# Second batch's query-key product and scores behind more first-batch work, GpSimd's outer normalization as add and multiply

## What was changed

The first batch's value tiles stay together, `pt` of the first batch and the first half of its `av` come ahead of the second batch's `qk`, and the second batch's scores come behind both its `loc` tiles, with `val` ahead of `pt`. The second batch's query and key rows are made at the step `loc` 0 of the second batch, where they were made at the last `pt` of the first. GpSimd's (x - mean) * rstd becomes (x + neg_mean) * rstd, and VectorE makes neg_mean in one more operation per batch.

```diff
--- before.py
+++ after.py
@@ -91,8 +91,8 @@
         loc, val, score, pt, av = ([tiles(kind, 0, b, n) for b in range(B)] for kind, n in
                                    (("loc", KD), ("val", NT), ("score", NT), ("pt", NT), ("av", KD)))
         return ([("qk", 0, 0, 0)] + down[:3] + score[0] + down[3:]
-                + loc[0] + t + val[0][:3] + [("qk", 0, 1, 0)] + val[0][3:] + pt[0]
-                + loc[1][:1] + av[0][:1] + score[1] + av[0][1:] + loc[1][1:] + pt[1] + val[1])
+                + loc[0] + t + val[0] + pt[0] + av[0][:1] + [("qk", 0, 1, 0)]
+                + loc[1][:1] + av[0][1:] + loc[1][1:] + score[1] + val[1] + pt[1])
 
     def outputs():
 
@@ -115,7 +115,7 @@
 ATT_SPLITS_AFTER = {("down", 0, 0, 1): (0,), ("down", 0, 0, 2): (1, 2), ("down", 0, 0, 3): (3,),
                     ("up", 0, 1, 1): (4,), ("up", 0, 1, 2): (5,), ("up", 0, 1, 3): (6,)}
 
-QK_ROWS_AFTER = {("down", 0, 1, 0): 0, ("pt", 0, 0, NT - 1): 1}
+QK_ROWS_AFTER = {("down", 0, 1, 0): 0, ("loc", 0, 1, 0): 1}
 
 
 def deferred(following):
@@ -250,6 +250,7 @@
         rstd = sb("rstd", [P, NS * NT])
         both = sb("both_norms", [P, B, 2, NT])
         minus_half = sb("minus_half", [P, NT])
+        neg_mean = sb("neg_mean", [P, B * NT])
         pos = sb("pos", [P, 6])
         soft = sb("soft_stats", [P, B * NT, 3])
 
@@ -271,6 +272,7 @@
         bn_done, mv_done, var_ready, rstd_ready = sem("bn_done"), sem("mv_done"), sem("var_ready"), sem("rstd_ready")
         outer_ready, outer_added, normed_ready = sem("outer_ready"), sem("outer_added"), sem("normed_ready")
         both_var_ready, both_ready = sem("both_var_ready"), sem("both_ready")
+        neg_mean_ready = sem("neg_mean_ready")
         affine_even, affine_odd = sem("affine_even"), sem("affine_odd")
         xt_hi, xt_lo = sem("xt_hi"), sem("xt_lo")
         x_done = sem("x_done")
@@ -428,12 +430,13 @@
             def add_outer(b):
 
                 pool.wait_ge(rstd_ready, roots_made("attention", b))
+                pool.wait_ge(neg_mean_ready, b + 1)
                 for t in range(NT):
                     n, c = NT * b + t, stat("attention", b) * NT + t
                     if n >= 2:
                         pool.wait_ge(outer_added, n - 1)
-                    nc.gpsimd.tensor_scalar(outer[:, t % 2], X[:, b, t], mv[:, c, 0:1], rstd[:, c:c + 1],
-                                            ALU.subtract, ALU.mult).then_inc(outer_ready, 1)
+                    nc.gpsimd.tensor_scalar(outer[:, t % 2], X[:, b, t], neg_mean[:, n:n + 1], rstd[:, c:c + 1],
+                                            ALU.add, ALU.mult).then_inc(outer_ready, 1)
                     pool.wait_ge(outer_ready, n + 1)
                     pool.wait_ge(normed_ready, NORMED[("t", 1, b, t)] + 1)
                     nc.gpsimd.tensor_tensor(X[:, b, t], X[:, b, t], outer[:, t % 2], ALU.add).then_inc(outer_added, 1)
@@ -661,6 +664,8 @@
                 if kind == "attention":
                     nc.vector.tensor_scalar(both[:, b, 0], mv[:, first:end, 1], 1.0 + EPS, EPS * EPS,
                                             ALU.mult, ALU.add).then_inc(both_var_ready, 1)
+                    nc.vector.tensor_scalar(neg_mean[:, NT * b:NT * (b + 1)], mv[:, first:end, 0], -1.0, None,
+                                            ALU.mult).then_inc(neg_mean_ready, 1)
                 nc.vector.tensor_scalar(ve[:, first:end], mv[:, first:end, 1], EPS, None, ALU.add)\
                     .then_inc(var_ready, 1)
```

## The computation

```python
x = x + 0.5 * ffn(layernorm(x))
x = x + attn(layernorm(x))          # attn adds its own input: the layer norm of x
x = x + 0.5 * ffn(layernorm(x))

def attn(x):                        # D = 256, query and key 32 wide, EXP = 512
    h = (x - mu) * rsqrt(var + 1e-5) * gamma + beta
    fused = h @ expand.T            # query, key, linear (512), pre_gelu (512)
    geglu = linear * gelu(pre_gelu) # first half is "local", second half is "value"
    scores = query @ key.T * scale + attn_mask      # causal, with a slope by distance
    attended = softmax(scores) @ value
    return x + concatenate([local, attended]) @ project.T

def ffn(x):                         # H = 1024
    return fwht(silu(x @ W1.T) * (x @ W3.T)) @ W2.T
```

## The kernel as it stood

| | |
|---|---|
| Time, median of 3 runs | 214.35 us (213.31 to 215.72) |
| Span of the profiled execution | 212.5 us |
| TensorE matmuls busy | 200.1 us (94%) |
| TensorE weight loads busy | 171.7 us (81%) |
| VectorE busy | 134.9 us (64%) |
| ScalarE busy | 96.7 us (46%) |
| GpSimd busy | 56.3 us (26%) |
| Mean granted TensorE clock | 0.976 |
| Chain that ended last | PE 80%, DVE 14%, issue 2% |

### One profiled run, no edit

One profiled execution on the slowest core, in us unless ns is written; L12 is line 12 of the kernel. 1 busy time (PEld: TensorE's weight loads), 2 busy tenths in 40 slices (PEclk: granted clock), 3 DMA queues, 4 the chain that ended last, 5 costly groups with the idle time before them and its releaser, 6 DMA issues.

```text
span 212.5 us, 3127 instructions
## 1 busy us (share of the span) xinstructions
PE 200.1 (94%) x1128; PEld 171.7 (81%) x1128; DVE 134.9 (64%) x295; ACT 96.7 (46%) x192; POOL 56.3 (26%) x46
## 2 busy tenths in 40 slices
PE   7699469999999999999699999999999999999995
PEld 2498348789988889988489889998888899888994
DVE  3759999975559874598948694865766411344501
ACT  2636227569247655347577870243556300344300
POOL 3599573700567800039800000101000000000000
PEclk9889979999999999999889999999999999999999
DMA  6951000170000002000020000000000010000011
GB/s 180 406 180 49 0 3 0 15 308 3 0 0 0 3 0 49 3 0 0 2 49 0 3 2 0 0 3 0 0 5 0 0 48 29 25 0 0 3 49 49
DMA packets 4654, 7.80 MB, mean 37 GB/s; under 512 B 800, under 2 KB 2976, under 8 KB 4384
## 3 DMA queue, kind: packets, MB, share of 16 engines
q1 hardware_dynamic: 4208, 7.21, 10.0%
q10 hardware_dynamic: 432, 0.39, 0.7%
HBM read 6.03 MB, written 1.05 MB: 33 GB/s over the span
## 4 chain that ended last, share of the span: by engine, by line
PE 80%; DVE 14%; issue 2%; DMA 1%; ACT 1%; POOL 0%; DVEq 0%; ACTq 0%
PE ring L880 48%; PE acc L880 30%; DVE hidden_T L729 4%; DVE w_split L634 3%; DVE gated L723 2%; PE acc L911 1%; DVE normed_T L756 1%; DVE normed L673 1%; DVE bn L655 1%; DMA residual<-x_in 1%; PE acc L979 1%; DVE affine_T L742 1%; DVE residual L794 0%; POOL rstd L444 0%; DVE mean_var L658 0%
## 5 line engine op out<-in xcount | busy, mean ns | idle before, releaser
L880 PE MATMUL ring<-normed_T,w_split 128*128 128x512 f32 (+1 forms) x396 | 94.4, 396 | 4.5 <-DVE gated L723 4.5
L880 PEld LDWEIGHTS ring<-normed_T,w_split 128*128 128x128 f32 x396 | 73.7, 195 | 20.5 <-DVE gated L723 5.6
L880 PEld LDWEIGHTS acc<-w_split,hidden_T 128*128 128x128 f32 x384 | 46.7, 191 | 0.3
L723 DVE TENSOR_TENSOR gated<-gated,ring 128x512 f32<-128x512 f32 (+1 forms) x44 | 27.7, 634 | 30.1 <-PE ring L880 26.4
L880 PE MATMUL acc<-w_split,hidden_T 128*128 128x256 f32 x384 | 46.9, 283 | 0.0
L514 ACT ACTIVATE gated<-ring 128x512 f32<-128x512 f32 (+1 forms) x44 | 24.3, 558 | 49.5 <-PE ring L880 49.4
L729 DVE TENSOR_TENSOR hidden_T<-gated,hidden_T 128x512 fp32r<-128x512 f32 x36 | 29.1, 807 | 5.2 <-ACT hidden_T L521 4.9
L521 ACT ACTIVATE hidden_T<-gated 128x512 fp32r<-128x512 f32 x36 | 22.6, 627 | 17.3 <-DVE gated L723 16.8
L794 DVE TENSOR_TENSOR residual<-residual,acc 128x256 f32<-128x256 f32 x24 | 10.1, 419 | 26.9 <-PE acc L880 26.9
L419 POOL TENSOR_TENSOR rstd<-var_eps,minus_half 128x4 f32<-128x4 f32 x5 | 5.5, 1096 | 40.5 <-DVE var_eps L664 40.5
L880 PE MATMUL acc<-proj_split,hidden_T 128*128 128x256 f32 x96 | 12.7, 287 | 0.0
(11 more groups left out here) (76 smaller groups left out, 189.2 us busy)
## 6 DMA issues: line engine op xcount, KB each, us to landing
w_raw<-w_in SPq DMA_DIRECT2D x8, 256.0 KB, 4.6
w_raw<-expand_in SPq DMA_DIRECT2D x1, 1152.0 KB, 5.1
w_raw<-w_in SPq DMA_DIRECT2D x1, 1024.0 KB, 6.7
out<-residual SPq DMA_DIRECT2D x8, 128.0 KB, 1.7
residual<-x_in SPq DMA_DIRECT2D x6, 128.0 KB, 6.5
w_raw<-proj_in SPq DMA_DIRECT2D x1, 512.0 KB, 6.6
normed<-normed SPq DMA_DIRECT2D x4, 128.0 KB, 2.2
residual<-x_in ACTq DMA_DIRECT2D x2, 128.0 KB, 3.0
```

The costliest lines, as they stand in the source:

```text
L723: nc.vector.tensor_tensor(tile, tile, linear, ALU.mult).then_inc(gate_ready, 1)
L880: return nc.tensor.matmul(out, stationary, moving, start=start, stop=stop)
```

## Timing with the edit

Run time went up by 3.7%.

| | before | after |
|---|---|---|
| Time, median of 4 runs | 214.18 us (213.31 to 215.72) | 220.99 us (219.56 to 222.78) |
| Ratio, 95% interval | | 1.0371 [1.0318, 1.0425] |
| Span of the profiled execution | 212.5 us | 217.3 us (time 219.56 us) |
| TensorE matmuls busy | 200.1 us | 200.9 us |
| GpSimd busy | 56.3 us | 51.6 us |

The kernel is slower by 6.8 us by the medians, which is 3.2%, and by 3.7% by the ratio, which would be 7.9 us. The ratios in this document compare fast runs with fast runs and are not the quotients of the two medians; where it matters both are given. The profiled execution is the fastest of the four after, and its span is 4.8 us over that of before. Two other executions had a span of 218.7 us at a mean clock of 0.969, and the slowest 220.5 us at 0.954: a part of the loss seems to come and go with the clock.

A forecast was written before the change was run, and what follows sets the result against it. TensorE was taken to bound the kernel. To the 214.18 us before, the prediction added 2.4 us around the first attention-value product and 0.3 us before the output projection, with nothing from GpSimd: 217.0 us, range 214.5 to 219.0.

The forecast's parts named there:

- the output projection may wait another 0.3 to 0.6 us for a bank; I take 0.3: Before the output projection, second batch's value gates behind softmax on VectorE: 0.3 to 0.6 us more wait, 0.3 taken.
- The first wait: Before the first attention-value product, TensorE waits from about 104.4 to about 108.5, about 4 us instead of 1.9.
- the head: Second batch's query-key product, fourth value tile, transposes and first attention-value product: end at 113.9 instead of 111.4, +2.4 us.
- The low clock: Behind TensorE's wait before the first attention-value product: low granted clock expected again, at the same price of 1.9 us.
- Of GpSimd's add and multiply nothing reaches the end: GpSimd's changed normalization: no effect on the kernel's end, as the sums it makes are used some 20 us later.
- The strongest other side: VectorE released early, clock not low after the new wait: 1.9 us mostly cancels 2.4; with shorter wait about 213.6 us.

## Looking back

### Why the prediction was wrong

The forecast was 217.0 us (214.5 to 219.0), slower by over 1% with a chance of 0.60. The kernel took 220.99 us. The direction was right; the loss was 6.8 us by the medians (3.7%, or 7.9 us, by the ratio) where 2.7 us was forecast.

**The main cause of the loss is a new wait of 3.1 us ahead of the output projection**, the largest part of the 6.8 us. The projection's bank comes free only when VectorE has made the low halves of the second batch's transposed probabilities, and the new order puts these behind the softmax and four value tiles on VectorE and ScalarE. Before, there was no wait at that place. With the tail of the order changed alone, the same wait of 3.11 us appeared and the kernel took 216.31 us for 212.77 (ratio 1.0141); with TensorE's new order kept and only ScalarE and VectorE turned to the probabilities before the value tiles, the wait vanished, the kernel took 216.56 us for 212.77, and the ratio fell from 1.0371 to 1.0129.

**The failed step: "the output projection may wait another 0.3 to 0.6 us for a bank; I take 0.3".** Of the terms of the forecast this one was furthest off. The mechanism was seen and mis-sized tenfold: 3.1 us. From the end of the scores to the first low half took 9.6 us, while TensorE had 6.5 us of work to cover it, the value tiles and the transposes. The prediction gives no account of that stretch; in it are two loads of ScalarE's function table, 1.28 us each: for the exponentials, and back to Gelu, with the value gates waiting for the second. The low half of a local tile also stood ahead of the softmax until 120.9 us. What went before made no difference: TensorE came to the projection at 125.95, 126.3 and 123.8 us in three profiles (the changed kernel twice, and the tail alone), and waited 3.11 us in each. Both the stretch and the work that covers it start from TensorE's own scores, so an earlier arrival moves the end of the wait with it.

**The first wait: right in kind, about 0.8 us too long.** The prediction had TensorE wait about 4 us before the first attention-value product, for the transposed probabilities' low halves, and lose 2.4 us in the head by it; it waited 3.18 us (3.23 and 3.31 in two later profiles), for just that. Before, it waited 1.90 us at this place, for the last normalized tile. At full clock, the four value tiles, transposes, `qk` and one attention-value product took 13.34 us after (97.91 to 111.25 us), 12.1 us in the kernel with the tail changed alone (96.86 to 107.00, and half of 3.94 us), and 11.0 us in the kernel with GpSimd's part alone (100.42 to 109.42, and the same half). So the head lost 1.2 us in all. Against the old order with the same GpSimd operations it lost 2.4 us, which is the forecast, and GpSimd's part, which the forecast had at nothing, gave 1.1 us of it back. This split is an estimate: the new order with GpSimd's old operations was not run.

**The low clock: wrongly taken as one event at a fixed price in both kernels.** The prediction charged 1.9 us of low clock behind the first wait, before and after, so that it cancelled. It is neither certain nor single. The changed kernel has two waits of over 3 us, and the granted clock fell to between 0.5 and 0.65 behind the second alone in one profile and behind both in another, at 1.5 to 1.6 us each; behind the 1.9 us wait of the old order it fell in one profile (matmuls at 2.38 and 2.40 us for six) and not in that of the kernel with the tail alone (1.62 and 1.55). With 11 extra matmuls in each wait the clock stayed at 1.0 and the ratio was 1.0189 instead of 1.0371. By sizes: 3.1 us of second wait and 1.2 us of head make 4.3 of the 6.8 us; the other 2.5 us (3.6 us of the ratio's 7.9) is left for the low clock, against up to 3.1 us that the profiles show of it behind the two waits, less what the kernel before sometimes pays. The mean clocks point the same way: 0.954 to 0.977 in the eight executions of the changed kernel, 0.968 on average, and 0.976 to 0.992 in the 20 of the kernel before that ran beside the experiments, 0.983 on average. That difference of 0.015 over some 219 us is worth 3.3 us at most, by estimate; some of it may fall early in the kernel, as the clock was low at some time between 20 and 40 us in every profile, before and after. The split of these 2.5 us between the two places isn't settled: extra matmuls in the first wait alone, with the second wait repaired, gave 1.0106 [1.0035, 1.0177], not separable from 1.0129 without them (216.56 us for 212.77; 215.61 for 213.94 with them).

**"Of GpSimd's add and multiply nothing reaches the end": wrong, to the good side.** That part alone made the kernel 0.5% faster (0.9948 [0.9907, 0.9989]), about 1.1 us (211.87 us for 212.77). GpSimd's outer normalization fell from 1535 to 977 ns on average, and VectorE, working beside it, went through the stretch that TensorE waits for in 4.96 us for 6.06; in the changed kernel it took 4.93 us. Nothing waits for GpSimd's sums there, but VectorE's subtractions of two SBUF tiles took longer where they met GpSimd's addition of two tiles (1.24 us for 0.68), and with a shorter operation ahead of them the additions fell at other times.

**The strongest other side** (the low clock not coming back, for 213.6 us) did not come: in the profile where it stayed away behind the first wait, the second wait took more than that gave. Neither the 3.1 us wait nor the 1.2 us in the head needs the clock to explain it: both are measured at full clock.

### What to carry to other kernels

When all engines walk one list, moving a step on the bound engine moves it on the evicting engines too: for each moved step, add up what now stands ahead of its last reader on every engine, table loads included, and compare that with the bound engine's own work up to the next use of the bank. Where only the evicting engines' order is at fault, give them a list of their own; here that took back the second wait. Still no kernel with a changed order was as fast as the one before (the best had a ratio of 1.0106); only GpSimd's part alone was faster. Low clock behind a wait should be priced as a chance at each wait, not as a constant that cancels.

### What the runs showed of the hardware

GpSimd's tensor-scalar operation on 128x256 took 1.28 us as subtract and multiply and 0.61 us as add and multiply, on the first tile of the second batch in each case, with no VectorE operation on two SBUF tiles beside it; over all eight tiles the means were 1535 and 977 ns.

VectorE's subtraction of two 128x512 tiles took 1.24 and 1.25 us where GpSimd's addition of two tiles began just before it (before, and with the tail alone), and 0.71 and 0.68 us where that addition was over and the outer normalization ran beside it (the changed kernel, and GpSimd's part alone). Where a subtraction had begun first (before, at 99.87 us), it took 0.69 us, and the addition that began at 100.03 us took 1.12 us for the usual 0.73. The Trainium skill, GPSIMD Engine Reference, section Specifications, says that GpSimd's interfaces to SBUF are shared with VectorE, with contention for VectorE instructions that have two SBUF inputs. The rows beside the addition agree; beside GpSimd's outer normalization, which reads one SBUF tile, the subtractions were as short as without it (0.42 us on 128x256, 0.68 us on 128x512). No run moved the addition alone, so that it is the contention that lengthened them rests on these coincidences in time.

A wait of 1.90 us was enough for the granted clock to fall to 0.60 and 0.55 in the next windows of one execution, while one of 3.18 us left it at 1.00 in another: the length of a wait alone does not tell whether the clock falls.
